# Gated cross-attention and routed experts on one core: other operands for the matmuls without a use in the routing stage

**Profiler page.** The page is one execution under the profiler, slowest core; times in us unless marked ns, Lnnn a source line. Parts: engine busy times, 40 slices in busy tenths (PEclk is TensorE's granted clock), DMA queues, the critical chain, the costliest instruction groups (busy, mean ns, idle before and its releaser), DMA issues.

```text
span 259.6 us, 5710 instructions
## 1 busy us (share of the span) xinstructions
PE 228.1 (88%) x1515; PEld 202.7 (78%) x1516; DVE 119.4 (46%) x392; ACT 109.2 (42%) x245; POOL 136.8 (53%) x127
## 2 busy tenths in 40 slices
PE   0899799979985858899999999999999999999930
PEld 0742678868864747799999999999999999999830
DVE  0398416897666870424444333434344344333420
ACT  2014344646646004517535829327476433332210
POOL 3000000860952878962896598993998983321020
PEclk9999959999999777999999999999999999999996
DMA  4997001165183002195147019174102011011000
GB/s 107 371 395 301 0 0 43 42 221 196 42 312 145 1 3 81 23 348 158 42 149 265 26 25 353 38 269 149 32 0 80 0 61 46 15 29 43 5 24 18
DMA packets 11187, 28.93 MB, mean 111 GB/s; under 512 B 2094, under 2 KB 7601, under 8 KB 10130
## 3 DMA queue, kind: packets, MB, share of 16 engines
q1 hardware_dynamic: 6208, 21.17, 23.0%
q0 software_dynamic: 2064, 5.12, 6.5%
q10 hardware_dynamic: 2882, 2.24, 2.6%
HBM read 24.33 MB, written 4.72 MB: 112 GB/s over the span
## 4 chain that ended last, share of the span: by engine, by line
PE 77%; POOL 9%; DVE 4%; issue 3%; DMA 2%; ACT 2%; SPq 0%; ACTq 0%; POOLq 0%; DVEq 0%
PE ps L859 28%; PE ps L875 18%; PE ps L842 6%; PE ps L684 4%; PE ps L725 3%; PE ps L745 3%; POOL wgu L364 2%; PE ps L727 2%; DMA wqT<-in_WqT 2%; PE ps L714 2%; PE ps L766 2%; DVE xn L917 2%; PE ps L705 2%; POOL xin L436 2%; PE ps L833 2%
## 5 line engine op out<-in xcount | busy, mean ns | idle before, releaser
L859 PE MATMUL ps<-wgu,xhT 128*128 x480 | 81.7, 326 | 1.8 <-DVE xhT L1075 1.2
L364 POOL TENSOR_TENSOR wgu<-raw_gu,wgu (+1 forms) x16 | 51.2, 3230 | 52.5 <-ACT wgu L526 52.4
L859 PEld LDWEIGHTS ps<-wgu,xhT 128*128 128x128 f32 x480 | 76.4, 188 | 2.5 <-issue 2.5
L875 PE MATMUL ps<-wd,hT 128*128 x360 | 50.0, 287 | 1.9 <-DVE hT L1085 1.9
L875 PEld LDWEIGHTS ps<-wd,hT 128*128 128x128 f32 x360 | 46.3, 189 | 4.9 <-issue 2.2
L436 POOL DMA_INDIRECT xin<-x_rows,table x23 | 22.6, 982 | 32.7 <-DVE xin L1103 27.9
L1095 DVE TENSOR_TENSOR A<-xin,ps 128x352 f32<-128x352 f32 x40 | 20.8, 521 | 30.5 <-PE ps L859 22.9
L605 ACT ACTIVATE hT<-ps 128x512 fp32r<-128x512 f32 x20 | 11.9, 594 | 51.1 <-PE ps L842 51.1
L441 POOL DMA_INDIRECT out<-xin,table x20 | 20.3, 1016 | 21.1 <-DVE xin L1103 16.0
L1103 DVE SCALAR_TENSOR_TENSOR xin<-ps,tg,xin 128x256 f32<-128x256 f32 x20 | 9.7, 484 | 37.2 <-PE ps L875 37.2
L613 ACT ACTIVATE xin<-ps 128x352 f32<-128x352 f32 x40 | 18.2, 463 | 19.0 <-PE ps L859 18.0
(11 more groups left out here) (153 smaller groups left out, 290.0 us busy)
## 6 DMA issues: line engine op xcount, KB each, us to landing
raw_gu<-in_Wgu SPq DMA_DIRECT2D x8, 1408.0 KB, 6.4
both<-in_Wd SPq DMA_DIRECT2D x8, 640.0 KB, 4.2
xin<-in_x SPq DMA_DIRECT2D x8, 256.0 KB, 7.9
x_rows<-x ACTq DMA_DIRECT2D x8, 256.0 KB, 2.2
both<-in_ctxT SPq DMA_DIRECT2D x1, 960.0 KB, 8.1
both<-in_WdL SPq DMA_DIRECT2D x8, 64.0 KB, 5.0
xin<-x_rows,table POOLq DMA_INDIRECT x23
out<-xin,table POOLq DMA_INDIRECT x20, 2.8
```

The source lines that it names most:

```text
L364: ins = pool.tensor_tensor(lo, src, hi, ALU.subtract)
L859: last = pe.matmul(ps[:, g, 0:HALF], xhT[:, (3 + q) % 2, x_part, c, :], wgu[:, slot, w_part, c, g, :].rearrange("p o n -> p (o n)"), start ...
L875: last = pe.matmul(ps[:, 6, 0:H], hT[0:rows_, x_part, c, :], wd[0:rows_, slot, w_part, c, :].rearrange("p o n -> p (o n)"), start=(c == 0 ...
```

**Timings so far.**

| what | value |
|---|---|
| median of 3 runs | 263.64 us (262.06 to 264.52) |
| the profiled execution's own time | 261.39 us |
| its span | 259.6 us |
| busy: TensorE, its weight loads | 88%, 78% |
| busy: VectorE, ScalarE, GpSimd | 46%, 42%, 53% |
| granted TensorE clock, mean of the span | 0.957 |
| granted clock, 84.8 to 86.8 us / 86.8 to 87.8 us / 88 to 92 us | 0.50 / 0.79 / 1.00 |
| granted clock, 92 to 96 us / 96 to 100 us / 100 to 101 us / from 101 us | 0.76 / 0.50 / 0.57 / 1.00 |

**Task.**

```python
x = x + tanh(g_xattn[0]) * xattn(layernorm(x), ctx, Wq, bq, Wk, bk, Wv, bv)     # x (8, 256, 256), ctx (8, 120, 256)
# in the experts: hidden 256, inner 704, E = 8
routing_indices = argmax(einsum('sbh,eh->sbe', h, router_w))
for e in range(E):
    mask = (routing_indices == e)[..., None]
    xe = where(mask, h, 0.0)
    g = einsum('sbh,ih->sbi', xe, gate_w[e])
    u = einsum('sbh,ih->sbi', xe, up_w[e])
    ye = einsum('sbi,hi->sbh', silu(g) * u, down_w[e])
    out = out + where(mask, ye, 0.0)
x = x + tanh(g_ffn[0]) * out                                                     # h = layernorm(x)
```

**Patch.** Both bursts multiply 128 columns of the first expert's high fp32r weights, as the moving operand, with a 128 x 128 block of the same weights as the stationary one; the block is another one for each matmul, 8 blocks in turn. Before, both operands were constant bf16 tiles. A wait for the high part of the first expert's weights is put ahead of the first burst. The numbers of matmuls stay at 64 and 48, and the result tile is the same.

```diff
             def spin(n):
 
-                for _ in range(n):
-                    pe.matmul(ps[:, 1, 0:P], ones_b[:], tri[:], start=True, stop=True)
-
+                for k in range(n):
+                    pe.matmul(ps[:, 1, 0:P], wgu[:, 0, 0, k % C, k // C % 4, 0:P], wgu[:, 0, 0, 0, 0, P:2 * P],
+                              start=True, stop=True)
+
+            pe.wait_ge(a_hg, 1)
             spin(64)
             pe.wait_ge(v_lo, 1)
             pe.wait_ge(p_lo, 1)
```

**Outcome.** New time over old: 1.0455, so slower.

The changed kernel takes 274.86 us (median of 10 runs, 271.6 to 276.67); the kernel before, on the same chip, 262.21 us. The ratio is 1.0455, 95% interval 1.0388 to 1.0522: slower by 4.5%, beyond the range of the prediction. The profiled execution took 273.81 us, its span is 272.0 us, the mean granted clock 0.902 (0.957 before).

A forecast was written before the change was run, and what follows sets the result against it. GpSimd was taken to bound the kernel until about 109 us, then TensorE. First tile late by 1.1 + 0.5 - 0.4 = 1.2 us, less 0.6 slack, leaves 0.6, up to 1.5; forecast 264.5 us, range 262.0 to 272.0.

The forecast's parts named there:

- The step of the sum that failed: Both bursts: half clock to about 87.3 us in the first, then full through the second, 48 x 0.115 = 5.5 us.
- The price of a piece: One new idle matmul loading 128 fp32 columns, in either burst: 115 ns at full clock, 230 at half.
- the 1 us: Delay forecast from the whole change: first tile 1.2 us late, 0.6 left after slack, up to 1.5 at 125 ns a piece.
- The rival with its price: Second burst: the clock stays at half, giving about 270 us; no separate chance given.
- The rival ahead of it: Both bursts: 128 fp32r columns stream at four cycles each, 213 ns a piece, about 276 us; no separate chance given.
- The 0.6 us of slack: Ahead of the third tile's up projection: TensorE idled 0.6 us for GpSimd's weights, to be subtracted from the first tile's lateness.

**Why the prediction was wrong.**

The main cause, shown by the traces and by the runs: each new matmul waits for its own load of 128 fp32 columns, which at half clock takes 214 ns while the 128 columns that it then streams need 107 ns; and the granted clock never left 0.50 through both bursts. 64 of them took 13.89 us (4.87 before) and 48 took 10.48 us (5.06 before), and TensorE goes through both bursts before work on which the end depends. The kernel took 274.86 us against 262.21.

- **The step of the sum that failed: the clock.** The prediction let the clock rise about 2.5 us into the first burst, "as before", and stay full, since the wait between the bursts shrank. It carried the rise seen with the bf16 burst over to matmuls that wait for their loads, and gave no other reason than that TensorE would not idle. TensorE did not idle inside the bursts, 2.00 us busy of every 2.00, and the granted clock was 0.50 from before 82 us to about 116.4 us. The wait for loads inside a burst does not show as idle time. Two runs took that wait away, each from another side, and in both the clock rose within the first burst: with 256 streamed columns instead of 128 the kernel took 263.03 us (ratio 1.0057, 0.9992 to 1.0122), and with a block of 64 columns to load instead of 128 it took 261.2 us (0.9932, 0.9819 to 1.0045). So neither the type nor the changing block nor the data keeps the clock down. A third run says the same of the block and the data: with the same places read as bf16 the clock rose, and the kernel took 262.1 us. Nor does the level ahead of the burst: with half as many of the new matmuls the clock was at 1.00 until shortly before the first burst, and at 0.50 through both bursts all the same.
- **What the Trainium skill says of it.** The Trainium skill, "TensorE: Matmul & The Clock Gate", section "What's actually happening", has it that "the default state is throttled, and activity releases the throttle". The trace agrees for the bf16 burst, whose clock was full from 88 to 92 us. In the changed kernel about 28 us of bursts and routing matmuls, nearly all of them busy by the profile, went by with the clock at 0.50.
- **The price of a piece was about right at half clock, and nothing speaks against it at full clock.** Forecast were 230 ns at half clock and 115 ns at full clock. (The two rows that these came from give 113 and 118 ns, where the prediction has 110 to 118.) Measured were 214 ns at half clock. The new matmuls never ran at full clock; with 256 columns streamed behind the same load the step there was 119 ns, which the load cannot exceed. The first burst was forecast at 8.6 us and took 13.89, the second at 5.5 and took 10.48: the clock makes that difference. In the run with 256 columns, where the clock did rise, they took 9.09 and 5.89 us, and that kernel's 263.03 us beside 262.0 is the size of the 1 us that the prediction had for the whole change, though its interval does not tell 1 us from nothing.
- **The price of a load in the Trainium skill.** The Trainium skill, "TensorE: Matmul & The Clock Gate", section "LDWEIGHTS (loading the stationary operand)", gives the time of a load as its columns divided by 1.2 GHz. That is an estimate of 107 ns for 128 columns. The step of 119 ns at full clock does not contradict it; at half clock the measurement, 214 ns, is twice as much and decides.
- **What is lost where.** A run with half the counts kept the step and the half clock, but took away the overrun: 265.02 us (1.0113, 1.0026 to 1.02). So about 3 us come from expert tiles that start at half clock, chiefly a first up projection of 6.26 us instead of 4.1, and some 10 us from bursts that last too long. With only the second burst changed the kernel took 269.36 us (1.0357, 1.0209 to 1.0505); the first turn then came 5.3 us late, against 11.1 with both changed.
- **The rival with its price.** The prediction named a clock that stays at half in the second burst, at about 270 us. That mechanism came about, and in the first burst too; with the second burst alone changed it is the 269.36 us above. The rival ahead of it, four cycles a column at full clock and 276 us, comes near the measured time by chance and is not what happened: with a block of 64 columns the step at half clock was 107 ns, one cycle a column.
- **The 0.6 us of slack were not there.** The prediction took TensorE's idle time of 0.6 us ahead of the second up projection (it calls it the third tile's) for a wait for the third expert's weights, written by GpSimd. In the changed kernel these were ready at about 109.4 us, the projection started at 120.00, and the gap ahead of it was 0.57 us, as before; over all eight kernels traced it was 0.54 to 0.58 us. So TensorE waited there for nothing that the profile shows, and lateness of the first turn is not absorbed: with 256 columns the first turn came 0.9 us late, and so did the second up projection.
- **Still open.** In the profiled execution of the changed kernel the last down projection ran mostly at half clock, 4.14 us instead of 2.60. It did so as well with half the counts (4.08), without bursts (3.88), with only the second burst changed (4.08) and with the 64-column block (3.98), whose bursts had raised the clock, but not with 256 columns or with the places read as bf16 (2.60 each). One profile of each cannot tell if the change has a part in it.

**What to carry to other kernels.**

In these runs the clock rose in every first burst whose columns followed each other without gaps at half clock (a step of 107 ns for 128 columns, of 213 for 256), and in neither of the two first bursts that had gaps (214 ns for 128 columns). So before idle matmuls are put in to raise the clock, compare the step between them with their columns at 1.2 GHz; 32-bit operands with a full block to load and few columns to stream leave gaps that no busy share shows. And give such a burst no more length than the wait it stands in, at half clock: here 64 and 48 pieces of 214 ns cost some 10 us by their length alone, while all that the bf16 bursts won was the 2 us between a kernel with none (263.98 us) and the one with them (262.0; ratio 1.0088, 1.0037 to 1.0138).

**What the runs showed of the hardware.**

- A load of 128 fp32 columns set a step of 214 ns at half clock, and at most 119 ns at full clock: it goes with the granted clock. A block of 64 columns did not show behind 128 streamed columns, 107 ns at half clock.
- 128 fp32r columns streamed at one cycle a column, like bf16 ones: a step of 107 ns at half clock with the 64-column block.
- The clock stayed at 0.50 from before 82 us to about 116.4 us while TensorE was busy nearly all the time, and rose some 5 us into the first up projection, whose matmuls stream 352 columns each.
